# Row maxima of attention scores in pieces of 512, 512, 404 and a shared 348 columns, and the layernorm scaling moved to VectorE

## The edit

VectorE makes all 16 layernormed tiles: four ahead of the units of the prologue as before, and the other twelve between those units, in place of GpSimd. The four pieces of 400, 400, 402 and 402 columns of each tile become two of 512 (w), one of 404 (m), and a rest of 174, which two neighbouring tiles share in one unit of 348 columns a head (r). So a chunk has 14 units in place of 16, in an order that differs between even and odd chunks; the number of units in each window changes, and so does the place of the third unit in a window.

```diff
@@ -30,9 +30,11 @@
 TLAST = T - (TT - 1) * P
 TE = T + 1
 STEPS = CHUNKS * TT
-HALF = 400
-MPIECES = [(0, HALF), (HALF, HALF), (2 * HALF, HALF + 2), (TE - HALF - 2, HALF + 2)]
-UNITS = (TOK // CHUNKS) * len(MPIECES)
+WIDE, MIDDLE = 512, 404
+REST = TE - 2 * WIDE - MIDDLE
+MORDER = [["m0", "w00", "m1", "w01", "w10", "r0", "w11", "m2", "w20", "m3", "w21", "r2", "w30", "w31"],
+          ["w00", "m0", "w01", "m1", "w10", "r0", "w11", "m2", "w20", "m3", "w21", "w30", "r2", "w31"]]
+UNITS = len(MORDER[0])
 RING = 4
 APART = 2 * P
 SCALE = float(D) ** -0.5
@@ -60,8 +62,8 @@
 OUT3 = ["D3'", "Oa3'", "Ob3'"]
 PREP = [f"{k}{n}" for k in "KQV" for n in range(4)]
 BEFORE_M = ["K0", "K1", "K2", "K3", "Q0"]
-WITHIN_M = {6: "Q1", 9: "V0", 12: "V1", 14: "V2"}
-TURNED_WITHIN = {3: 10, 7: 12, 10: 14}
+WITHIN_M = {5: "Q1", 8: "V0", 10: "V1", 12: "V2"}
+TURNED_WITHIN = {3: 10, 6: 12, 9: 14}
 SHALLOW = 2
 PROLOGUE = BEFORE_M + [WITHIN_M[n] for n in sorted(WITHIN_M)] + ["T0"]
 D_AT, OA_AT, OB_AT, T_AT = (2, 14), (6, 18), (8, 20), (9, 21)
@@ -81,8 +83,19 @@
 assert len(LAST) == 4 * CHUNKS + N_WT
 
 
-TWO_UNITS = [3, 2, 2, 4, 3, 2, 2, 2, 2, 3, 3, 2, 2]
+TWO_UNITS = [2, 2, 2, 2, 2, 2, 2, 2, 2, 3, 2, 2, 3]
 EARLY = sum(TWO_UNITS[-2:])
+
+
+def max_unit(c, n):
+
+    name = MORDER[(c + 1) % 2][n]
+    j = int(name[1])
+    if name[0] == "r":
+        return [j, j + 1], 3, 2 * WIDE + MIDDLE, REST
+    if name[0] == "m":
+        return [j], 2, 2 * WIDE, MIDDLE
+    return [j], int(name[2]), WIDE * int(name[2]), WIDE
 
 
 def desk_order(first=False, last=False):
@@ -198,7 +211,7 @@
         w_hi_qk = [sb(f"w{n}_hi", [P, KT, P], F32R) for n in "qk"]
         w_lo_qk = [sb(f"w{n}_lo", [P, KT, P], F32R) for n in "qk"]
         w_o = sb("w_o", [P, M])
-        mx = sb("mx", [P, 2, TOK // CHUNKS, len(MPIECES)])
+        mx = sb("mx", [P, 2, TOK // CHUNKS, 4])
         nm = sb("nm", [P, 2 * TOK // CHUNKS])
         nmT = sb("nmT", [2 * TOK // CHUNKS, P], F32R)
         att.close()
@@ -498,10 +511,6 @@
             weights_low("Q", 0)
             first_differences(0)
             first_differences(1)
-            pool.wait_ge(rs_ready, 2)
-            for j in range(4, TOK):
-                nc.gpsimd.tensor_scalar(xn[:, j, :], xacc[:, j, :], mv[:, j, 0:1], rs[:, j:j + 1],
-                                        ALU.subtract, ALU.mult).then_inc(xn_ready, 1)
             first_differences(2)
             first_differences(3)
             for kt in range(KT):
@@ -740,15 +749,19 @@
                     last = nc.vector.tensor_copy(extra, quad[n % 4][:, cols - 1:cols])
                 last.then_inc(took_dve, 1)
 
-            def unit_max(g, n, deep):
-
-                bank = mpair[(g * UNITS + n) % SHALLOW] if deep else mpair[0]
-                j, u = n // 4, n % 4
+            def unit_max(p, c, n, deep):
+
+                g = p * CHUNKS + c
+                bank = mpair[(c * UNITS + n) % SHALLOW] if deep else mpair[0]
+                tiles, u, _, w = max_unit(c, n)
                 if n == 0 and not (isinstance(g, int) and g == 0):
                     dve.wait_ge(nm_ready, g)
                 dve.wait_ge(max_full, g * UNITS + (n + 1))
-                nc.vector.tensor_reduce(mx[:, :, j, u], bank[:, :, 0:MPIECES[u][1]], AX.X, ALU.max)\
-                  .then_inc(max_free, 1)
+                maxima = mx[:, :, tiles[0]:tiles[-1] + 1, u]
+                scored = bank[:, :, 0:len(tiles) * w].rearrange("p h (j n) -> p h j n", n=w)
+                if len(tiles) == 1:
+                    maxima, scored = mx[:, :, tiles[0], u], bank[:, :, 0:w]
+                nc.vector.tensor_reduce(maxima, scored, AX.X, ALU.max).then_inc(max_free, 1)
                 if n == UNITS - 1:
                     dve.wait_ge(max_free, g * UNITS + UNITS)
                     nc.vector.tensor_reduce(nm[:, :], mx[:, :, :, :].rearrange("p h j u -> p (h j) u"), AX.X,
@@ -851,31 +864,39 @@
 
             for n in range(1, 8, 2):
                 take_turned(n, *turned_to(n))
+            def scale_tokens(c):
+
+                for j in range(4 * c, 4 * c + 4):
+                    nc.vector.tensor_scalar(xn[:, j, :], xacc[:, j, :], mv[:, j, 0:1], rs[:, j:j + 1],
+                                            ALU.subtract, ALU.mult).then_inc(xn_ready, 1)
+
             layernorm_stats(range(0, 4), 0)
             layernorm_stats(range(4, 8), 0)
             dve.wait_ge(sd_ready, 1)
             nc.vector.reciprocal(rs[:, 0:4], sd[:, 0:4]).then_inc(rs_ready, 1)
             dve.wait_ge(rs_ready, 1)
-            for j in range(4):
-                nc.vector.tensor_scalar(xn[:, j, :], xacc[:, j, :], mv[:, j, 0:1], rs[:, j:j + 1],
-                                        ALU.subtract, ALU.mult).then_inc(xn_ready, 1)
+            scale_tokens(0)
             layernorm_stats(range(8, 12), 0)
             lower_half(8)
             lower_half(9)
             layernorm_stats(range(12, TOK), 0)
             desk_piece(-1, "Q0", 0)
             for n in range(UNITS):
-                unit_max(0, n, True)
+                unit_max(0, 0, n, True)
                 if n == 1:
                     dve.wait_ge(sd_ready, 2)
                     nc.vector.reciprocal(rs[:, 4:TOK], sd[:, 4:TOK]).then_inc(rs_ready, 1)
+                    dve.wait_ge(rs_ready, 2)
+                    scale_tokens(1)
+                if n in (5, 8):
+                    scale_tokens(2 + n // 8)
                 if n - 1 in TURNED_WITHIN:
                     lower_half(TURNED_WITHIN[n - 1])
                     lower_half(TURNED_WITHIN[n - 1] + 1)
                 if WITHIN_M.get(n - 1) == "Q1":
                     desk_piece(-1, "Q1", 0)
             for n in range(EARLY):
-                unit_max(1, n, True)
+                unit_max(0, 1, n, True)
 
             def window(p, b, first=False, last=False):
                 order = desk_order(first, last)
@@ -890,18 +911,18 @@
 
                     second = quarters and quarters[0][1] > 0
                     for chunk, n in units[:1]:
-                        unit_max(p * CHUNKS + chunk, n, False)
+                        unit_max(p, chunk, n, False)
                     if held:
                         desk_piece(*held)
                     if second:
                         normalise_one()
-                    for chunk, n in units[1:3]:
-                        unit_max(p * CHUNKS + chunk, n, False)
+                    for chunk, n in units[1:2]:
+                        unit_max(p, chunk, n, False)
                     if 2 * d in order:
                         desk_piece(p, order[2 * d], 1 - b)
                     normalise_one()
-                    for chunk, n in units[3:]:
-                        unit_max(p * CHUNKS + chunk, n, False)
+                    for chunk, n in units[2:]:
+                        unit_max(p, chunk, n, False)
                     if not second:
                         normalise_one()
                     held = (p, order[2 * d + 1], 1 - b) if 2 * d + 1 in order else None
@@ -1153,7 +1174,7 @@
             def unit_scores(q, c, n, b, deep):
 
                 bank = mpair[(c * UNITS + n) % SHALLOW] if deep else mpair[0]
-                j, u = c * 4 + n // 4, n % 4
+                tiles, _, k0, w = max_unit(c, n)
                 if n == 0:
 
                     pe.wait_ge(hi_ready, q * 8 + (len(BEFORE_M) + c))
@@ -1163,10 +1184,10 @@
                     pe.wait_ge(max_free, c * UNITS + n - SHALLOW + 1)
                 else:
                     pe.wait_ge(desk_free, 4)
-                k0, w = MPIECES[u]
-                for h in range(2):
-                    own = slice(h * D, (h + 1) * D)
-                    last = mm(bank[:, h, 0:w], q_hi[b][own, j * P:(j + 1) * P], k_hi[b][own, k0:k0 + w])
+                for m, j in enumerate(tiles):
+                    for h in range(2):
+                        own, tok = slice(h * D, (h + 1) * D), (4 * c + j) * P
+                        last = mm(bank[:, h, m * w:(m + 1) * w], q_hi[b][own, tok:tok + P], k_hi[b][own, k0:k0 + w])
                 last.then_inc(max_full, 1)
 
             def scores(p, i, b):
@@ -1225,13 +1246,11 @@
                         values(p, 2 * d - 1, b)
                     if 2 * d in order:
                         desk_piece(p, order[2 * d], 1 - b)
-                    for u in units[2:3]:
-                        unit(*u)
                     if d and not middle:
                         values(p, 2 * d - 1, b)
+                    for u in units[2:]:
+                        unit(*u)
                     values(p, 2 * d, b)
-                    for u in units[3:]:
-                        unit(*u)
                     if 2 * d + 1 in order:
                         desk_piece(p, order[2 * d + 1], 1 - b)
                 values(p, STEPS - 1, b)
```

## The program it belongs to

```python
def reference(x, ctx, g_xattn, g_ffn, Wq, Wk, Wv, Wo, w_gate, w_up, w_down):
    # x (1, 2048, 256), ctx (1, 1601, 256), 16 heads of 64, ffn 768
    q = _layernorm(x)
    Q, K, V = ...                                  # einsum per head, float32
    A = softmax(Q @ K.T / sqrt(64), axis=-1)       # 2048 x 1601 for each head
    x = x + tanh(g_xattn[0]) * (A @ V, heads side by side) @ Wo
    x = x + tanh(g_ffn[0]) * ffn(_layernorm(x))    # act_qdq, 4-bit weights, sigmoid gate
    return x
```

## Where the time went without the edit

| | |
|---|---|
| time, median of 3 (range) | 1420.97 us (1420.42 to 1422.59) |
| profiled execution, its span | 1424.48 us, 1422.7 us |
| TensorE matmuls busy | 1286.8 us (90%) |
| VectorE busy | 953.1 us (67%) |
| GpSimd busy | 977.0 us (69%) |
| reduces of a unit on VectorE | 502 records, mean 993 ns, 498.3 us |
| unit matmuls on TensorE | 1004 records, mean 427 ns, busy 216.4 us |
| TensorE idle before unit matmuls until a reduce | 25.5 us, 28 times |
| chain that ended last | TensorE 63%, VectorE 27% |

### Profiler output for the unedited kernel

The page is one execution under the profiler, slowest core; times in us unless marked ns, Lnnn a source line. Parts: engine busy times, 40 slices in busy tenths (PEclk is TensorE's granted clock), DMA queues, the critical chain, the costliest instruction groups (busy, mean ns, idle before and its releaser), DMA issues.

```text
span 1422.7 us, 20436 instructions
## 1 busy us (share of the span) xinstructions
PE 1286.8 (90%) x7146; PEld 710.2 (50%) x7146; DVE 953.1 (67%) x1256; ACT 605.6 (43%) x740; POOL 977.0 (69%) x450
## 2 busy tenths in 40 slices
PE   5899999999999899999999999999998889599238
PEld 3555545554555455545554555455554434277137
DVE  4766667666766576667666676667668874758972
ACT  3354444444444344444443444444443334247730
POOL 5677787778777778787878787888787777302100
PEclk8899999999999999999999999999999989699669
DMA  4000000000000000000000000000001000000001
GB/s 120 8 5 1 1 12 5 1 1 13 5 1 1 6 14 1 1 2 15 1 1 3 16 1 1 1 16 1 1 1 49 1 0 1 22 1 0 0 0 59
DMA packets 24446, 13.98 MB, mean 10 GB/s; under 512 B 13962, under 2 KB 24076, under 8 KB 24332
## 3 DMA queue, kind: packets, MB, share of 16 engines
q1 hardware_dynamic: 24332, 12.53, 3.1%
HBM read 10.29 MB, written 2.10 MB: 9 GB/s over the span
## 4 chain that ended last, share of the span: by engine, by line
PE 63%; DVE 27%; issue 4%; ACT 2%; POOL 2%; SPq 1%; DMA 0%; DVEq 0%; POOLq 0%
PE scores L1060 19%; PE desk L1060 16%; PE ob L1060 15%; PE mb L1060 11%; DVE mx L750 11%; DVE desk L800 8%; DVE lanes L934 1%; POOL psum_p L461 1%; DVE o_sb L803 1%; DVE xacc L784 1%; DVE gate L1032 1%; ACT up L709 1%; PE scores L1079 1%; DVE gate L1005 1%; PE desk L1142 1%
## 5 line engine op out<-in xcount | busy, mean ns | idle before, releaser
L461 POOL TENSOR_TENSOR psum_p<-psum_p,ring 128x1024 f32<-128x1024 f32 (+1 forms) x352 | 838.2, 2381 | 146.4 <-ACT ring L627 111.6
L750 DVE TENSOR_REDUCE mx<-mb 128x2 f32<-128x804 f32 (+1 forms) x502 | 498.3, 993 | 301.9 <-PE mb L1060 301.3
L627 ACT ACTIVATE ring<-scores 128x1024 f32<-128x1024 f32 (+1 forms) x416 | 404.1, 1022 | 396.9 <-PE scores L1060 396.4
L1060 PE MATMUL ob<-ring,v_pair 128*64 128x512 f32 (+1 forms) x1664 | 407.5, 609 | 0.1
L1060 PE MATMUL mb<-k_hi,q_hi 64*128 64x402 f32 (+1 forms) x1004 | 216.4, 427 | 39.2 <-DVE mx L750 25.5
L1060 PEld LDWEIGHTS mb<-k_hi,q_hi 64*128 64x128 f32 x1004 | 94.8, 185 | 262.5 <-DVE mx L750 160.5
L1060 PEld LDWEIGHTS ob<-ring,v_pair 128*64 128x64 f32 (+1 forms) x1664 | 103.5, 137 | 177.0 <-issue 141.0
L1060 PE MATMUL scores<-q_hi,d_hi 64*128 64x512 f32 (+1 forms) x832 | 167.1, 397 | 0.0
L1060 PE MATMUL scores<-q_hi,d_lo 64*128 64x512 f32 (+1 forms) x832 | 166.6, 395 | 0.0
L1060 PE MATMUL scores<-q_lo,d_hi 64*128 64x512 f32 (+1 forms) x832 | 166.1, 394 | 0.0
L457 POOL TENSOR_TENSOR psum_p<-ring 128x1024 f32<-128x1024 f32 x32 | 75.8, 2368 | 98.5 <-ACT ring L627 84.4
(11 more groups left out here) (189 smaller groups left out, 1174.8 us busy)
## 6 DMA issues: line engine op xcount, KB each, us to landing
xacc<-in_x SPq DMA_DIRECT2D x4, 512.0 KB, 6.8
out<-xacc SPq DMA_DIRECT2D x4, 512.0 KB, 3.0
v_pair<-in_ctx SPq DMA_DIRECT2D x2, 768.0 KB
w_k<-in_L_xattn_Wk SPq DMA_DIRECT2D x16, 64.0 KB, 2.0
w_q<-in_L_xattn_Wq SPq DMA_DIRECT2D x16, 64.0 KB, 2.0
w_v<-in_L_xattn_Wv SPq DMA_DIRECT2D x16, 64.0 KB, 2.1
w_o<-in_L_xattn_Wo SPq DMA_DIRECT2D x8, 128.0 KB, 2.1
shift<-nmT SPq DMA_DIRECT2D x64, 2.0 KB
```

Source lines behind the costliest of these rows:

```text
L461: nc.gpsimd.tensor_tensor(acc, acc, ring[0:rows, i % RING, :], ALU.add).then_inc(added, 1)
L627: nc.scalar.activation(ring[0:rows, i % RING, :], sc[i % 2][0:rows, :], ACT.Exp, scale=SCALE)\
L750: nc.vector.tensor_reduce(mx[:, :, j, u], bank[:, :, 0:MPIECES[u][1]], AX.X, ALU.max)\
L1060: return nc.tensor.matmul(out_, lhsT, rhs, start=start, stop=stop, skip_group_check=onto)
```

## Expected

TensorE was taken as all but saturated from prologue to feed-forward part, so unit cost and waits for VectorE to clear mb count. 1421 - 8 (waits) + 3 (wide reduces) - 3 (prologue) = 1413 us, 8 times in 10 between 1399 and 1434.

## On the chip

About level: a run takes 0.36% less time than it did.

The changed kernel takes 1417.97 us (median of 22 runs, 1413.75 to 1421.37), the kernel before in the same measurement 1423.97 us (22 runs): a ratio of 0.9964, 95% interval 0.9955 to 0.9973, 6.0 us faster. Measured again beside other kernels it came to 0.9969 (0.9955 to 0.9983). The span of the profiled execution went from 1422.7 to 1416.2 us.

The account below looks back on a forecast made before the run.

Parts of the forecast that it names:

- Fewer starts: TensorE: dropping 64 of 512 unit starts at about 0.1 us saves 6 us, which the shared units take back.
- a floor: Shared units: weight loading, read from 66-column matmuls every 0.11 us, adds 0.1 us a shared unit, cancelling the 6 us.
- The way to slower that I had named: Shared units: 1.67 ns a column, a pair of 174 takes 0.29 us, 19 us more, 1432 us; slower overall 0.31.
- Waits: TensorE waiting for the maxima, 25.5 us: some 8 us back, 3 us lost where wide reduces meet the reciprocals.
- their meeting with the reciprocals: VectorE: wide reduces, 1.22 us for 0.99, meet the reciprocals and lose 3 us.
- Prologue: Tiles moved from GpSimd to VectorE: TensorE starts 3 to 4 us earlier, VectorE gains 4 us of work; 3 us net.
- The first step: Prologue: with the tiles on VectorE, TensorE starts 3 to 4 us earlier.

Follow-up runs that it names:

- the scaling alone: Kernel before with its old 16 units a chunk; only the twelve tiles made on VectorE, four each after units 1, 6 and 9: 1420.12 us, ratio 0.9989.

## Afterwards

### Why the gain was smaller than forecast

The forecast was 8 us: nothing from fewer starts, 5 from waits, 3 from the prologue. 6.0 us were measured (1423.97 to 1417.97 us). The direction was right and each of the three terms was off: they came to 10.9 us gained, 2.2 lost and 2.3 lost. That the total lies near the forecast is luck; the errors cancelled. (The time itself, 1417.97 us for a forecast of 1413, is 5 us off; 3 of them are the kernel before, 1423.97 us in this measurement and 1421 in the three runs that I started from.)

The main cause of the measured gain is that a chunk starts 14 units on TensorE in place of 16. A unit is the matmuls whose scores one reduce on VectorE takes; it holds TensorE from its start to the next instruction's start, and its wait is the time by which the instruction ahead of it lasted longer than normal. The time that units held TensorE in the steady part, from the first scores to the output product, fell from 157.4 us (482 units) to 146.5 us (425), 10.9 us, while the waits ahead of them rose from 67.3 to 69.5 us, and the prologue ended 2.3 us later; 10.9 less 2.2 and 2.3 is 6.4 us, and the spans of the two profiled executions differ by 6.5. So close a match is chance, as the steady part of one kind of kernel scattered by up to 5.3 us between traces (1156.6 to 1162.0). With the new pieces alone, twelve tiles still on GpSimd, the ratio to the kernel before was 0.9965 (0.9951 to 0.9979), with the whole change on the same chip 0.9969; with the scaling alone it was 0.9989 (0.9973 to 1.0004). The gain belongs to the pieces, though an earlier measurement of them alone gave only 0.9989 (0.9978 to 0.9999). Number and places of the units changed together, and no run tells the two apart.

- **Fewer starts, forecast 0.** I sized a start at 0.1 us, 6 us for 64 units, and took the same 6 us back for the shared units, because matmuls of 66 columns followed each other only every 0.11 us, which I read as a floor. Both sizes missed. A unit held TensorE 0.327 us on the mean, 0.15 us more than 402 columns in full flow (0.18 us). I had priced it by one whose weights were loaded ahead of it, at 0.27 us; one that starts together with its load takes 0.38 (475.33 to 475.71 us in the kernel before), and 52 of the 57 units that are gone were of this kind. So a start that was saved was worth some 0.2 us (10.9 us over 57 units) and not 0.1. And the shared unit took 0.29 us, where I had put 0.37. The 66-column matmuls use all 128 rows; the pieces of 174 columns go in pairs on the two halves of the rows, and the floor did not carry over. The Trainium skill, "TensorE: Matmul & The Clock Gate", section "Packing small matmuls — row/col tiling", says that a weight load overlaps with a running matmul only where the row groups differ. The 0.29 us for four weight loads and four matmuls agrees, but no run here isolates the loads. The way to slower that I had named, 1.67 ns a column at narrow width, is excluded by the same 0.29 us: two pairs would have taken 0.58.
- **Waits, forecast 8 back and 3 lost.** This is the step that failed most. With the wide units reduced over only 404 of 512 columns, 1.00 in place of 1.22 us, the waits fell by 16.7 us and the kernel ran at 0.9867 of the one before, 13.8 us under the changed kernel. So wide reduces cost about 14 us where I had put 3, and without that cost the waits came down 14.5 us from before where I had put 8. I priced only their meeting with the reciprocals. The one bank mb makes every wide reduce part of a turn, unit, reduce, next unit; where VectorE is just behind, as after a reciprocal or in the windows (two steps of scores and values) that still have three units, the 0.22 us of longer reduce pass straight into TensorE's wait. VectorE is busy only 67% of the span, and its total fell (953.1 to 943.4 us busy); the share said nothing about the turn.
- **Prologue, forecast 3 us earlier.** It ended 2.3 us later. The first step was right: TensorE began to turn the second group 3.1 us earlier. It was lost at the last group of four tiles, which VectorE makes behind unit 8: TensorE waited 2.03 us, and its next projection took 3.11 us in place of 2.05, at a lower granted clock. With that group made after unit 6 the wait went, and the scores came 36.97 us after the first projection, for 39.32 in the changed kernel and 36.85 before. Even then the prologue was not 3 us shorter than before, so the start won on TensorE is not what sets its end. The rest lies on VectorE: without a pause it reduces the early units of the next chunk, five now (three of them wide) and no longer four, and that took 5.4 us for 3.7; TensorE's first scores stand behind the last of them. The pieces alone, with five early units and the tiles on GpSimd, also started their scores later (58.45 and 58.87 us, 57.67 before). Four early units with the new pieces were not tried.

What stays open is the scatter: one kernel's runs spread over up to 8.8 us (1417.35 to 1426.10 with the scaling alone), so the worth of the earlier last group could not be read from times.

### What to carry to other kernels

Where two engines hand one buffer back and forth, price a new tile size by the whole turn, the time of the producer, the consumer and the hand-over, in the windows where the consumer is just behind; the share of busy time hides it. Cutting the consumer's work in one run, as a probe, showed in one number what its latency cost (some 14 us). And work moved to a faster engine must also be placed by the time its result is needed: four tiles made two units too late cost the prologue 2.35 us (39.32 us from the first projection to the first scores, for 36.97).

### What the runs showed of the hardware

A unit of two matmuls of about 400 columns held TensorE 0.28 us (median of 111) where its weights were loaded ahead, and 0.38 us (median of 175) where its first matmul started together with the load; with 512 columns 0.33 (104) and 0.43 us (123). In 152 of the 175 the load came within 0.25 us of the end of the reduce before. So a reduce that ends only when TensorE has come free costs it 0.1 us beside the idle time.

Four matmuls of 174 columns, two on each half of the rows, held TensorE 0.29 to 0.30 us, while matmuls of 66 columns over all 128 rows followed each other every 0.11 us: a floor seen in one form should not be carried to the other.

```profile
core 0: us, PE busy (x), PEclk, DMA share, GB/s
...
46.00:50.00 4.00, 3.93 (x25) 0.70 0.00 0
```

and with the pieces alone, where nothing was waited for there:

```profile
core 0: us, PE busy (x), PEclk, DMA share, GB/s
...
46.00:50.00 4.00, 3.93 (x36) 1.00 0.00 0
```

The value projection (16 records) took 3.11 us in the first, 2.05 us in the second. Both, and the kernel before too, ran the first scores after the prologue at 0.43 us a pair, the spacing of the lower level (1.2 GHz; granted clock 0.50 from 57 to 64 us in the changed kernel), for 0.23 at the full one.

VectorE's tiles, four at a time, took 1.38 us before the change and 1.37 us at 42.79 us in the changed kernel, but 1.84 and 2.19 us at 27.01 and 34.77, while GpSimd was at work (up to 35.8 us, so for part of the second). That the two engines hold each other up there was not tried by itself.
